# The first block of a relational graph layer gathers rows of x ahead of the loop and is summed behind it; nine resident slices are loaded between the counts' slices

**Profiler page.** One profiled execution on the slowest core, in us unless ns is written; L12 is line 12 of the kernel. 1 busy time (PEld: TensorE's weight loads), 2 busy tenths in 40 slices (PEclk: granted clock), 3 DMA queues, 4 the chain that ended last, 5 costly groups with the idle time before them and its releaser, 6 DMA issues.

```text
span 1553.1 us, 26572 instructions
## 1 busy us (share of the span) xinstructions
PE 1225.3 (79%) x7894; PEld 893.3 (58%) x7895; DVE 796.6 (51%) x2019; ACT 780.4 (50%) x1594; POOL 778.4 (50%) x842
## 2 busy tenths in 40 slices
PE   6577777777676777777777774798859999999995
PEld 3366666666665666666566663555425555545455
DVE  3786857777686867777686785222401100000115
ACT  4487968788786877878787884000000000000011
POOL 3377777777777777777777777774000000000000
PEclk9798989999999999999898997699879999999998
DMA  9339869787797979777786889799998989797960
GB/s 280 152 56 130 116 98 132 117 118 109 110 137 108 136 112 133 106 115 109 110 130 101 123 128 138 252 395 361 365 420 326 366 308 394 280 405 281 403 228 21
DMA packets 235669, 307.19 MB, mean 198 GB/s; under 512 B 189213, under 2 KB 192561, under 8 KB 235553
## 3 DMA queue, kind: packets, MB, share of 16 engines
q1 hardware_dynamic: 206473, 278.38, 69.6%
q0 software_dynamic: 26176, 26.63, 10.0%
q10 hardware_dynamic: 2904, 0.94, 0.4%
HBM read 211.95 MB, written 93.91 MB: 197 GB/s over the span
## 4 chain that ended last, share of the span: by engine, by line
PE 38%; POOL 25%; DMA 12%; issue 12%; DVE 5%; ACT 3%; SPq 3%; ACTq 1%; DVEq 1%; POOLq 0%
POOL body L647 25%; PE ps L1591 21%; DMA body<-rel_rows,body 6%; PE ps L1515 5%; PE ps L1424 4%; DMA body<-weights_t 3%; PE ps L1434 3%; ACT body L742 2%; DVE body L1020 2%; SPq L528 2%; PE ps L1322 1%; DMA counts_t_last<-body 1%; DMA counts_t<-body 1%; PE ps L1543 1%; SPq L563 1%
## 5 line engine op out<-in xcount | busy, mean ns | idle before, releaser
L647 POOL DMA_INDIRECT body<-rel_rows,body x806 | 766.2, 951 | 245.9 <-issue 238.0
L1424 PE MATMUL ps<-body 128*128 128x175 f32 (+5 forms) x2418 | 489.7, 357 | 166.4 <-ACT body L742 154.9
L1424 PEld LDWEIGHTS ps<-body 128*128 128x128 f32 (+1 forms) x2418 | 378.8, 172 | 244.4 <-issue 193.1
L742 ACT ACTIVATE body<-body 128x175 f32<-128x175 bf16 (+3 forms) x808 | 327.5, 477 | 109.8 <-DVE body L1020 84.6
L1591 PE MATMUL ps<-body 128*64 128x375 f32 (+1 forms) x2250 | 355.4, 462 | 27.9 <-DMA body<-weights_t 27.9
L1591 PEld LDWEIGHTS ps<-body 128*64 128x64 f32 x2250 | 187.6, 136 | 187.3 <-issue 116.2
L1434 PE MATMUL ps<-body 128*128 128x65 f32 x1612 | 221.8, 284 | 63.5 <-DMA body<-rel_rows,body 55.5
L1434 PEld LDWEIGHTS ps<-body 128*128 128x128 f32 x1612 | 210.5, 203 | 88.7 <-issue 66.9
L1020 DVE TENSOR_SCALAR body<-body 128x175 bf16<-128x175 f32 (+3 forms) x808 | 245.1, 364 | 0.6 <-issue 0.6
L735 ACT COPY body<-ps 128x950 f32 x203 | 197.4, 973 | 74.3 <-DVE body L998 73.1
L773 ACT COPY y_t<-ps 128x375 f32<-128x375 f32 (+1 forms) x45 | 20.2, 449 | 317.3 <-PE ps L1591 317.3
(11 more groups left out here) (191 smaller groups left out, 434.0 us busy)
## 6 DMA issues: line engine op xcount, KB each, us to landing
body<-weights_t SPq DMA_DIRECT2D x140, 937.5 KB, 7.8
weights_t<-body SPq DMA_DIRECT2D x120, 312.5 KB
counts_t<-body SPq DMA_DIRECT2D x120, 312.5 KB
body<-counts_t SPq DMA_DIRECT2D x40, 937.5 KB, 9.1
body<-rel_rows,body POOLq DMA_INDIRECT x806, 2.5
rel_rows<-body SPq DMA_DIRECT2D x12, 1024.0 KB, 5.9
body<-weights_t_last SPq DMA_DIRECT2D x25, 312.5 KB, 3.0
weights_t_last<-body SPq DMA_DIRECT2D x5, 312.5 KB
```

The lines of the kernel that those rows point to most:

```text
L647: pool.indirect_dma_start(out=gathered[:, b % 2, G * k + s, 0:F], out_offset=None, in_=y_dram[:, :], in_offset=bass.IndirectOffsetOnAxis(a ...
L742: last = act.activation(key_w[:, b, KO[s]:KO[s] + KW[s]], key_b[:, b, KO[s]:KO[s] + KW[s]], ACT.Copy, scale=e_stage[:, half, s0 + s, 2:3])
L1424: last = pe.matmul(ps[:, 2 * b + m, CH * SUB[s][0]:CH * SUB[s][1]], sel[:, b, s, :], key[:, b, KO[s]:KO[s] + KW[s]], start=(s == 0), stop= ...
```

**Starting point.**

| What | Value |
|---|---|
| time, median of 3 | 1557.99 us (1552.28 to 1560.1) |
| the profiled execution | 1554.94 us, span 1553.1 us |
| TensorE busy | 1225.3 us (79%) |
| VectorE / ScalarE busy | 796.6 / 780.4 us |
| GpSimd busy | 778.4 us |
| HBM read / written | 211.95 / 93.91 MB |

**Task.**

```python
def layer0(x, weight, src, dst, etypes):          # 16 relations, weight[r] is 64 x 64
    msg = zeros
    for r in range(16):
        msg = msg + (x[src] * (etypes == r)[:, None]) @ weight[r]
    return segment_sum(msg, dst)

def layer1(x, src, dst, W, b):                    # mean of the neighbours
    agg = segment_sum(x[src], dst) / max(degree, 1)
    return concatenate([agg, x]) @ W.T + b

def spmm(x):                                      # layer 2 once, layer 3 four times
    return segment_sum(x[src] * edge_weight[:, None], dst)

x = layernorm(x + layer0(...))                    # x1
x = layernorm(x + layer1(...))                    # x2
x = layernorm(x + spmm(x))                        # x3
# layer 3: u1..u4 = repeated spmm of x3; |u1-u2|, |u2-u4|, ... through fc_w, bias, prelu
x = layernorm(x + layer3(...))
```

**Modification.** Block 0 no longer takes rows of `rel_rows`. GpSimd gathers the rows of x of its 28 tiles at the start, before its weight loads. Behind the loop VectorE makes for each of these tiles a selection over 20 nodes times 16 relations, TensorE sums the rows of x by node and relation in four PSUM banks, and 16 products with the relation weights give the block's sums, which are added to `acc`. The loop works on blocks 1 to 24, the ten frames behind it on block 25, and blocks 26 to 28 stay for later. The instructions that work out the flag move behind the loop. Nine of the resident slices get places that are free during the counts product, and SyncE issues one of them behind every third load of the counts' slices, from the sixth on; four of the others follow when x1 is complete, two after the own products. The transposed x1 gets a place of its own, so that its copies no longer wait for the last stores.

```diff
@@ -52,10 +52,19 @@
 ST = SF * G
 LOOPS = 12
 SUMS = 2 * SF * LOOPS
-ROWS = 2 * KF * LOOPS
+ROWS = 2 * KF * LOOPS + KF
 AHEAD = [0, 1, 1, 0, 1, 1, 0, 1, 1, 1]
-MID = NB - 4
+MID = NB - 3
 assert len(AHEAD) == NF - SUMS and sum(AHEAD) == KF and ROWS == KF * (MID - 1)
+
+
+
+ZS, ZB, ZW = 4, 11, 20
+Z_NODES = [(max(ZS * t - ZB, 0), ZS * t - ZB + ZW) for t in range(NT)]
+Z_END = Z_NODES[-1][1]
+ZC = ZW * RELS
+ZN = 512 // RELS
+assert Z_END <= PC
...
+
+PLACES = [0, 1, 2, 9, 10, 11, 12, 13, 14, 3, 4, 7, 8, 5, 6]
+EARLY = 9
...
         x0 = sb("x0", [P, CH, F])
         tab_flag = sb("tab_flag", [1, 1], I32)
         tab_end = sb("tab_end", [1, CH], I32)
         y_t = sb("y_t", [P, COLS + P - PC])
...
 
-        body.at = resident_start
+        def place(n):
+            return resident_start + slice_bytes * n
+
+        body.at = rows_end
         x1t = body.take([F, CH * P])
-        assert body.at <= stage_end
-        group_bytes = CG * slice_bytes
-        body.at = resident_start + 2 * group_bytes
...
@@ -502,6 +547,7 @@
         def _(sp):
 
             x_view = x_in.rearrange("(c p) f -> p c f", p=PC)
+            sp.dma_start(z_src[:, :], src_in[0:NT * P].rearrange("(t p) -> t p", p=P)).then_inc(z_src_loaded, 16)
             sp.dma_start(x0[0:96, :, :], x_view[0:96, :, :]).then_inc(x_loaded, 16)
             sp.wait_ge(x_zero, 1)
             sp.dma_start(x0[96:112, :, :], x_view[96:112, :, :]).then_inc(x_loaded, 16)
...
+            def keep(j):
+                sp.dma_start(resident[:, PLACES[j], :], weights_t[0][R_SLICES[j][0], R_SLICES[j][1]]).then_inc(resident_landed[j], 16)
+
             for n, (g, cg) in enumerate(FIRST_ORDER):
                 sp.wait_ge(slice_used, n + 1)
                 if g == GROUPS - 1:
                     sp.dma_start(ring[:, n % CG, 0:LASTB * SL], counts_t[1][cg]).then_inc(landed[n % CG], 16)
                 else:
                     sp.dma_start(ring[:, n % CG, :], counts_t[0][g, cg]).then_inc(landed[n % CG], 16)
-
-            def keep(r):
-                for cg in range(CG):
-                    sp.dma_start(resident[:, CG * (RES - 1 - r) + cg, :], weights_t[0][R_GROUPS[r], cg]).then_inc(resident_landed[r][cg], 16)
+                if n == CG - 1:
+                    sp.wait_ge(late_made, 1)
+                    sp.wait_ge(x_through, 1)
+                if n in KEEP_AT:
+                    keep(KEEP_AT.index(n))
 
...
-            keep(0)
-            load(1, 0)
-            load(1, 1)
-            keep(1)
-            for n in range(2, CG):
+            for j in range(EARLY, 13):
+                keep(j)
+            for n in range(CG):
                 load(1, n)
             sp.wait_ge(own_put, 2)
-            keep(2)
+            for j in range(13, RES * CG):
+                keep(j)
             for n in range(CG, len(STREAM)):
                 load(1, n)
             with sp.Fori(2, KP) as k:
...
+            pool.memset(z_rows[:, :, F:D1], 1.0).then_inc(z_ones, 1)
+            pool.wait_ge(z_idx_made, 1)
+            for t in range(NT):
+                pool.indirect_dma_start(out=z_rows[:, t, 0:F], out_offset=None, in_=x_in[:, :],
+                                        in_offset=bass.IndirectOffsetOnAxis(ap=z_idx[:, t:t + 1], axis=0)).then_inc(rows_landed[0][t // G], 16)
             pool.dma_start(l1_rows[:, 0, :], l1_w[:, 0:F]).then_inc(w_loaded, 16)
...
-            for b in range(MID):
+            for b in range(1, MID):
                 gather(b)
 
             pool.wait_ge(flag_ready, 1)
...
             stage_sums(0, 0)
-            stage_rows(0, 0)
+            stage_rows(1, 1)
             act.sem_inc(evicted, 1)
...
                     if j % SF == 5:
-                        act.wait_ge(dsel_ready, KF * (2 * it + j // SF) + 2)
+                        act.wait_ge(dsel_ready, KF * (2 * it + j // SF + 1) + 2)
                         act.sem_inc(act_passed, 1)
-                        stage_rows(2 * it + j // SF + 1, 1 - j // SF)
+                        stage_rows(2 * it + j // SF + 2, j // SF)
                     put_out(f - 1, 1 - j % 2, q, q2)
...
             put_out(NF - 1, (NF - 1) % 2, q, q2)
+            act.copy(late_dst[:, :], e_all[:, NT * MID:NT * NB, 3]).then_inc(late_made, 1)
+
+            act.wait_ge(z_one_step, 2)
+            act.copy(rel_one[0:F, :, 0:F], rel_sb[0:F, :, :]).then_inc(z_one_step, 1)
+            act.wait_ge(z_used, NT)
+            act.copy(z_sums[0:D1, 0:2 * ZN, :].rearrange(FLAT), ps[0:D1, 0:2, :].rearrange(FLAT)).then_inc(z_copied, 1)
 
             def group_out(k, g):
                 width = LASTB * BLK if g == GROUPS - 1 else GN
...
-            act.wait_ge(stage_free, 1)
...
 
+            v.wait_ge(z_src_loaded, 16)
+            v.tensor_copy(z_src_f[:, :], z_src[:, :]).then_inc(z_step, 1)
+            v.wait_ge(z_put, 1)
+            v.tensor_copy(z_idx[:, :], ps[:, 7, 0:NT]).then_inc(z_idx_made, 1)
+
...
+            v.scalar_tensor_tensor(out=z_key_f[:, :], in0=dst_f[0:NT, 0, :], scalar=float(RELS), in1=scr_f[0:NT, 0, :], op0=ALU.mult, op1=ALU.add).then_inc(z_step, 1)
...
+            v.tensor_copy(z_key[:, :], ps[:, 4, 384:384 + NT]).then_inc(z_key_made, 1)
+
+            v.memset(stage[:, :, :, FW:FW + 1], 0.0).then_inc(added, 1)
+            v.wait_ge(added, 1)
+            v.wait_ge(acc_made, 3)
+            v.sem_inc(dsel_ready, KF + 1)
...
+            with v.Fori(0, LOOPS) as it:
+                ...
+                        i = 2 * it + half + 1
+                        ...
+                        loop_rows(KF * i + k, (KF * half + KF + k) % 2, 1 - half, k)
...
-                        block_out(i - 1, 1, i)
+                        block_out(i - 1, 1 - i % 2, i)
                     if k == 3:
                         block_add(i - 1, c0)
                     k += 1
             q, q2, need = frame_values(v, NF)
             first_node(NF - 1, (NF - 1) % 2, q, q2, need)
-            block_out(MID - 1, 0, MID)
+            block_out(MID - 1, (MID - 1) % 2, MID)
             c0 = range_of(v, tab_c0, MID, CH - 1)
             block_add(MID - 1, c0)
-            v.wait_ge(acc_added, MID + 1)
+            v.wait_ge(acc_added, MID + 2)
+
+
+            v.wait_ge(z_key_made, 1)
+            v.memset(z_sums[0:D1, Z_END:P, :], 0.0)
+            v.memset(rel_one[0:D1, :, :], 0.0).then_inc(z_one_step, 1)
+            v.wait_ge(z_one_step, 1)
+            v.memset(rel_one[F:D1, :, F:D1], 1.0).then_inc(z_one_step, 1)
+            for t, (a, b) in enumerate(Z_NODES):
+                if t >= 2:
+                    v.wait_ge(z_used, t - 1)
+                v.tensor_scalar(z_sel[:, t % 2, 0:RELS * (b - a)], iota_f[:, 0:RELS * (b - a)], float(RELS * a), z_key[:, t:t + 1], ALU.add, ALU.is_equal).then_inc(z_sel_ready, 1)
+            v.wait_ge(z_used, NT)
+            v.tensor_copy(z_sums[0:D1, 2 * ZN:Z_END, :].rearrange(FLAT), ps[0:D1, 2:4, :].rearrange(FLAT)[:, 0:RELS * (Z_END - 2 * ZN)]).then_inc(z_copied, 1)
+            v.wait_ge(z_through, 1)
+            v.tensor_tensor(acc[0:PC, 0, :], acc[0:PC, 0, :], ps[0:PC, 4, 0:D1], ALU.add).then_inc(z_through, 1)
+            v.wait_ge(z_through, 2)
 
             flag = v.value_load(tab_flag[0:1, 0:1], min_val=0, max_val=TILES)
             x_steps = [0]
...
-                v.memset(e_all[:, NT * MID:NT * NB, 3], -1000.0).then_inc(x_reset, 1)
+                v.wait_ge(late_made, 1)
+                v.memset(late_dst[:, :], -1000.0).then_inc(x_reset, 1)
                 v.wait_ge(x_reset, CH + 4)
             v.sem_inc(x_through, 1)
 
...
             pe.wait_ge(ident_made, 1)
+            pe.wait_ge(z_step, 1)
+            pe.transpose(ps[:, 7, 0:NT], z_src_f[:, :], ident[0:NT, 0:NT]).then_inc(z_put, 1)
             pe.wait_ge(x_zero, 1)
             pe.wait_ge(x_loaded, 48)
             for q in range(-(-PAIRS // 4)):
...
 
-            for u in range(8):
+            for u in range(2):
+                y_unit(u)
+            pe.wait_ge(z_idx_made, 1)
+            for u in range(2, 8):
                 y_unit(u)
             edges((0, 1))
             for u in range(8, 12):
...
             pe.wait_ge(small_copied, 1)
+            pe.wait_ge(z_key_made, 1)
             pe.wait_ge(ones_set, 1)
 
             def shifted(i):
...
                     frame_sums(2 * SF * it + j, j % 2, G)
                     if k >= 0:
-                        i = 2 * it + half
+                        i = 2 * it + half + 1
                         if k == 2:
                             block_turn(i - 1)
-                        frame_rows(i, half, k, KF * i + k, (KF * half + k) % 2, 16 * G * it + 16 * G, G, k == KF - 1)
+                        frame_rows(i, 1 - half, k, KF * i + k, (KF * half + KF + k) % 2, 16 * G * (it + half) + 16 * G, G, k == KF - 1)
             k = 0
             for j in range(NF - SUMS):
                 f = SUMS + j
...
-                    frame_rows(MID - 1, 0, k, ROWS + k, k % 2, 16 * G * LOOPS + 16 * G, G, k == KF - 1)
```

(26 more changed lines are left out.)

**Effect.** The edit hardly moved the run time (+0.34%).

The changed kernel takes 1560.32 us (median of 20 runs), the kernel before beside it 1555.99 us: ratio 1.0034, 95% interval 1.0023 to 1.0045. It is slower by a third of a per cent. The profiled execution took 1557.68 us, with a span of 1555.8 us against 1553.1 us.

What follows compares the result with a forecast made beforehand. GpSimd's gathers were taken to set the pace first, the DMA queues from 978 us. The second product 10 us earlier, against 4 us of small delays, gave -6 us: 1551 us, range 1535 to 1565.

Steps and rivals of the forecast that it cites:

- Fewer gathers don't shorten the loop: GpSimd's gathers: 28 leave, late ones end near 1033 us, but the loop keeps 700 and ends near 948 us.
- The flag's chain, taken as 0 to 3 us: Small VectorE chain for the flag, moved behind the loop: a delay of 0 to 3 us.
- The later first gather, 0 to 4 us: Kernel start: small gathers' traffic beside the relation rows' stores, which release GpSimd, delays it by 0 to 4 us.
- The sums of the first block: 20 us, 0 to 3 of them outside the gap: Behind the loop: some 20 us of block 0's work in a stretch with TensorE little busy; 0 to 3 us don't fit.
- Nine early slices cost 20.5 us between the counts' slices: Counts product, from 978 us: nine resident slices add 20.5 us of DMA transfer, at 2.28 us a slice.
- Fewer late gathers return 6 us there: Counts product: 28 fewer gathers and some 3 us of slack return about 6 us; x1 completes some 14 us later.
- The first weight product stops starving: Behind x1: with nine slices in place it starts near 1132 us, takes about 74 us; second product 10 us earlier.
- The stated way to the other side: Resident slices delay the counts by 23 us, x gathers the release by 4 us: about 1566 us; slower given 0.17.

**Why the prediction was wrong.**

The prediction was 1551 us, some 6 us faster; the changed kernel took 1560.32 us against 1555.99 us, slower by a third of a per cent. The main cause of the loss: two pieces of work that the change puts at the loop's end delay the counts product, and they outweigh what it saves. They are the chain of small VectorE instructions for the flag and the sums of the first block. With both taken away from there (x1 then lacks block 0's messages) the changed kernel took 1547.85 us instead of 1567.47 us on the same chip, a ratio of 0.9924 to the kernel before instead of 1.0049. With the flag's chain alone put back ahead of the loop the ratio was 0.9964, with the sums alone left out 0.9958 (both on another chip), where the change as it is has 1.0034, and 1.0049 when repeated. Point by point:

- **Fewer gathers don't shorten the loop.** Right: it still holds 700 of them at 1.25 us each. The last gather starts at 1034.7 us instead of 1068.4 us, forecast near 1033.
- **The flag's chain, taken as 0 to 3 us.** Wrong, and the first step that failed. The prediction put this wait at nearly nothing and named no row in which the chain would fit. The trace before has no room for it: the chain of waits there has a piece of 10.08 us for a gather's landing (from 898.38 us), but that is the time under way; TensorE computed beside it and idled 0.38 us and 0.61 us on gathers. In the changed kernel the chain runs from 905.49 to 912.93 us, and TensorE idles 6.29 us behind it. Every trace with the chain at this place has such a wait, 6.29 to 8.57 us, and none with it ahead of the loop. With the 2.3 us of the later first gather it amounts to most of the 10.1 us by which the loop's last block addition moved; that is read from one trace each, and such places moved by up to 7.6 us between traces of kernels with the same loop. The flag's chain moved behind the loop in the kernel before, and nothing else, gave a ratio of 1.0035 (1.0006 to 1.0064).
- **The later first gather, 0 to 4 us.** Right: 60.2 us instead of 57.9 us.
- **The sums of the first block: 20 us, 0 to 3 of them outside the gap.** Wrong in size, and in what the gap was: the second step that failed. They last 29.4 us (from 957.50 us to the addition at 986.65 us plus its length). The 28 selections and their products take 18.7 us of it; selections wait for products and weight loads for selections, so the two engines take turns. The 16 products with the relation weights take 7.25 us, and from 979 to 987 us the granted clock was 0.59. The sums end just before the loads of the counts are issued (988.40 us), so they themselves fit. What the prediction left out is what stands behind them: x1's normalisation, its turning and the own products. In the kernel before the normalisation used the same gap, from 949.93 us; now it starts at 989.86 us, and the first slice is used 19.4 us after the loads were issued, where it was 12.2 us before. The stretch from the last block addition to the first slice grew from 43.3 to 50.6 us. With the sums left out it was 39.7 us, against 54.4 and 54.8 us with them on the same chip, so they cost some 15 us of that stretch and not 0 to 3. The Trainium skill ("TensorE: Matmul & The Clock Gate", Part 1: The HAM clock gate) says that the default state is throttled and that activity releases it, between 1.2 and 2.4 GHz. The trace agrees: behind waits on VectorE the clock was 0.50 from 987 to 997 us, and it was 0.98 from 1003 to 1008 us, where TensorE had no pause.
- **Nine early slices cost 20.5 us between the counts' slices.** Right: 20.6 us (105.0 us from the first slice to x1 complete with them, 84.4 us without, on another chip; 18.8 us between two traces of that chip). The 2.28 us of one slice came from a window at 421 GB/s; the changed kernel shows 421 GB/s from 1040 to 1060 us again. The Trainium skill ("DMA: Bandwidth & Descriptors", Specifications) puts the fabric's ceiling at 435 GB/s. The trace agrees: it stays under that.
- **Fewer late gathers return 6 us there.** Mis-sized: 10.8 us (95.2 us before, 84.4 us with one late block less and no early slices; 9.9 us between two traces of one chip).
- **The first weight product stops starving.** Right in mechanism: it ran without a pause from 1142.06 us, and the stretch from x1 complete to its end fell from 126.0 to 103.0 us, by 22.9 us; the forecast amounts to 24 us. It took 73.8 us to the end of its last piece, forecast 74 us, though the 1.65 us a slice in that forecast stands in no row: the row before gives 43.35 us for 24.9 slices, 1.74 us each. Its start was forecast near 1132 us; the 10 us between are the loop's late end and the sums (17.5 us), less the larger saving above (4.8 us) and some 3 us of a shorter way from x1 complete to the product.

The sum was forecast as -6 us; its parts as measured are +10.1 + 7.4 + (20.6 - 10.8) - 22.9 = +4.4 us up to the end of the first weight product. The time lay inside the stated range of 1535 to 1565 us only because that is wide: it lay on the other side of no change, and the parts named above as hidden made the difference. The stated way to the other side blamed the early slices, at about 1566 us; those pay for themselves, by 23.1 - 20.6 = 2.5 us in these traces and by 4.1 us in two of one chip. By the times this is a tendency: without early slices the ratio was 1.0072 (1.0047 to 1.0098), with them 1.0034 and 1.0049, each on a chip of its own.

**What to carry to other kernels.**

Work moved out of a loop "behind" it isn't off the path when the next stage starts from the loop's end: ask of each moved instruction what waits for it there, and of each gap what already uses it, and put work without a late input (here the flag's chain) where its engine waits anyway. In a chain of waits, a long DMA piece is transfer latency; how long an engine idled is read only from the idle time beside its own row. Loads brought forward between other loads at the full rate of the queues shift their cost into that stage almost one for one, and gain only what the queues would otherwise have left idle.

**What the runs showed of the hardware that was not expected.**

- The flag's chain of small VectorE instructions costs differently by place. Ahead of the loop it ended at 64.81 us, and the loop's first selection came at 66.69 us; with the chain away it came at 61.69 us, 5 us sooner, and those 5 us brought nothing that the end of the loop shows. TensorE's waits for gathers grew from 55.5 to 66.9 us in total, but when the changed kernel was run again on another chip they were 55.7 us. On a third chip these waits were only 8.9 us in the changed kernel with the chain put back ahead, and it was still faster than the kernel before (0.9964); why the chain costs less at the front there too stays open.
- Work on one partition was no faster for having only one. Two subtractions of 1 x 808 elements took 1.89 us, 0.95 us each, where two of 128 x 640 took 1.56 us, 0.78 us each: 1.2 ns for each element along the partition in both. Two reductions of 1 x 808, read with a stride of four elements, took 1.56 and 1.55 us, 1.9 ns an element, against 1.2 ns for one of 128 x 1280 (1.48 us).
- A gather's median landing was 2.5 us in both profiles of the first comparison and 9.6 us in that of the kernel before with the flag's chain moved behind the loop, run on another chip, while GpSimd's median for issuing one stayed at 944 ns in all three.
